# A small attention over sequences: channel sums and mixed values moved to TensorE, scores kept by lag

### What does this kernel compute?

```python
# S, B, H = 16, 256, 128;  NH, NKV = 16, 4;  HD = 8
qkv = jnp.einsum('sbh,oh->sbo', ln1, qkv_weight).reshape(S, B, NKV, (q_per_kv + 2) * HD)
...
scores = jnp.einsum('bgqsd,bgtd->bgqst', qb, kb) * scale
causal = jnp.tril(jnp.ones((S, S), bool))
scores = jnp.where(causal, scores, jnp.finfo(scores.dtype).min)
attn = jax.nn.softmax(scores, axis=-1)
ao = jnp.einsum('bgqst,bgtd->bgqsd', attn, vb)
...
proj = jnp.einsum('sbh,oh->sbo', ao, proj_weight)
h1 = hidden_states + proj
ln2 = _layer_norm(h1, ln2_weight, ln2_bias)
```

### Which lines change?

The products of a lag are made for all four groups into one buffer, groups 0 and 1 by GpSimd and 2 and 3 by VectorE, with two buffers for the 16 lags. In the loop of the scores they are written channel first, so that TensorE sums the 8 channels by 8 matrix products with the unit matrix into one bank; ScalarE takes the scaled sums out. Scores are kept by lag, maximum, subtraction and exponential are done lag by lag, and TensorE sums the exponentials. Products with the values are added up over the lags by TensorE in all eight banks; VectorE multiplies what it takes out of a bank by the reciprocal of the total. The last block has no scaling any more, and its TensorE loop is written out.

```diff
-        scores = core.sb("attn_scores", [P, TILES * HEADS, LAGS], ctx=ctx)
+        scores = core.sb("attn_scores", [P, LAGS, TILES * HEADS], ctx=ctx)
         mixed = core.sb("attn_mixed", [P, TILES, C], ctx=ctx)
-        products = core.sb("attn_products", [P, 2, TILES * PER * HD], ctx=ctx)
-        own = core.sb("attn_own_product", [P, TILES * PER * HD], ctx=ctx)
+        products = core.sb("attn_products", [P, 2, TILES * C], ctx=ctx)
...
+            first_of = lambda lag: 2 * lag * HEADS
+            of_lag = lambda lag: scores[:, lag, first_of(lag):]
+            POOL_GROUPS, DVE_GROUPS = (0, 1), (2, 3)
+
+            def score_products(eng, lag, groups):
                 count = TILES - 2 * lag
+                for g in groups:
+                    queries = by_group[:, 2 * lag:, g, 0:PER * HD].rearrange("p t (q d) -> p t q d", d=HD)
+                    keys = by_group[:, 0:count, g, PER * HD:(PER + 1) * HD].unsqueeze(2)
+                    out = products[:, lag % 2, :].rearrange("p (d t h) -> p t h d", d=HD, h=HEADS)
+                    last = eng.tensor_tensor(out[:, 0:count, g * PER:(g + 1) * PER, :], queries,
+                                             keys.broadcast_to([P, count, PER, HD]), ALU.mult)
+                return last
+
+            def value_products(eng, lag, groups):
                 count = TILES - 2 * lag
+                by_head = scores[:, lag, :].rearrange("p (t h) -> p t h", h=HEADS)
+                for g in groups:
+                    share_of = by_head[:, 2 * lag:, g * PER:(g + 1) * PER].unsqueeze(3)
+                    values = by_group[:, 0:count, g, (PER + 1) * HD:].unsqueeze(2)
+                    out = products[:, lag % 2, :].rearrange("p (t h d) -> p t h d", d=HD, h=HEADS)
+                    last = eng.tensor_tensor(out[:, 0:count, g * PER:(g + 1) * PER, :],
+                                             share_of.broadcast_to([P, count, PER, HD]),
+                                             values.broadcast_to([P, count, PER, HD]), ALU.mult)
+                return last
             @block.gpsimd
             def _(pool):
+                for lag in range(LAGS):
+                    if lag >= 2:
+                        pool.wait_ge(sums_up, lag - 1)
+                    score_products(pool, lag, POOL_GROUPS).then_inc(pool_products, 1)
+                for lag in range(LAGS):
+                    pool.wait_ge(exp_done, lag + 1)
+                    if lag >= 2:
+                        pool.wait_ge(values_added, lag - 1)
+                    value_products(pool, lag, POOL_GROUPS).then_inc(pool_values, 1)
...
             @block.scalar
             def _(act):
+                for lag in range(LAGS):
+                    act.wait_ge(sums_up, lag + 1)
+                    act.activation(of_lag(lag), core.bank[lag % 2][:, 0:(TILES - 2 * lag) * HEADS], ACT.Identity,
+                                   scale=SCALE).then_inc(scores_down, 1)
+                for lag in range(LAGS):
+                    act.wait_ge(shifted, lag + 1)
+                    act.activation(of_lag(lag), of_lag(lag), ACT.Exp).then_inc(exp_done, 1)
+
+            @block.tensor
+            def _(pe):
+                for lag in range(LAGS):
+                    columns = (TILES - 2 * lag) * HEADS
+                    pe.wait_ge(pool_products, lag + 1)
+                    pe.wait_ge(dve_products, lag + 1)
+                    if lag >= 2:
+                        pe.wait_ge(scores_down, lag - 1)
+                    by_channel = products[:, lag % 2, :].rearrange("p (d n) -> p d n", d=HD)
+                    for d in range(HD):
+                        last = pe.matmul(core.bank[lag % 2][:, 0:columns], core.ident[:], by_channel[:, d, 0:columns],
+                                         start=d == 0, stop=d == HD - 1)
+                    last.then_inc(sums_up, 1)
+                for lag in range(LAGS):
+                    pe.wait_ge(exp_done, lag + 1)
+                    last = pe.matmul(core.bank[0][:, first_of(lag):TILES * HEADS], core.ident[:], of_lag(lag),
+                                     start=lag == 0, stop=lag == LAGS - 1)
+                last.then_inc(total_up, 1)
+                for lag in range(LAGS):
+                    pe.wait_ge(pool_values, lag + 1)
+                    pe.wait_ge(dve_values, lag + 1)
+                    for b in range(PAIRS - 1, lag // 2 - 1, -1):
+                        if lag == 0 and b == 0:
+                            pe.wait_ge(share_ready, 1)
+                        low = max(PT * b, 2 * lag)
+                        columns = (PT * (b + 1) - low) * C
+                        last = pe.matmul(core.bank[b][:, PT * C - columns:PT * C], core.ident[:],
+                                         products[:, lag % 2, (low - 2 * lag) * C:(low - 2 * lag) * C + columns],
+                                         start=lag == 0, stop=lag == 2 * b + 1)
+                    last.then_inc(values_added, 1)
             @block.vector
             def _(dve):
+                def widen(lag):
+                    dve.wait_ge(scores_down, lag + 1)
+                    span = top[:, first_of(lag):]
+                    if lag == 0:
+                        dve.tensor_copy(span, of_lag(0))
                     else:
+                        dve.tensor_tensor(span, span, of_lag(lag), ALU.max)
+                    dve.drain()
+
+                def finish(b):
+                    dve.wait_ge(values_added, 2 * b + 2)
+                    shares = share[:].rearrange("p (t h) -> p t h", h=HEADS)
+                    for t in range(PT):
+                        dve.tensor_tensor(mixed[:, b * PT + t, :].rearrange("p (h d) -> p h d", d=HD),
+                                          core.bank[b][:, t * C:(t + 1) * C].rearrange("p (h d) -> p h d", d=HD),
+                                          shares[:, b * PT + t, :].unsqueeze(2).broadcast_to([P, HEADS, HD]), ALU.mult)
+
+                for lag in range(LAGS):
+                    if lag >= 2:
+                        dve.wait_ge(sums_up, lag - 1)
+                    score_products(dve, lag, DVE_GROUPS).then_inc(dve_products, 1)
+                    if lag >= 2:
+                        widen(lag - 2)
+                for lag in range(LAGS - 2, LAGS):
+                    widen(lag)
+                for lag in range(LAGS):
+                    dve.tensor_tensor(of_lag(lag), of_lag(lag), top[:, first_of(lag):],
+                                      ALU.subtract).then_inc(shifted, 1)
+                for lag in range(LAGS):
+                    if lag < 2:
+                        dve.wait_ge(exp_done, lag + 1)
                     else:
+                        if lag == 2:
+                            dve.wait_ge(total_up, 1)
+                            dve.reciprocal(share[:], core.bank[0][:])
+                            dve.drain()
+                            dve.sem_inc(share_ready, 1)
+                        dve.wait_ge(values_added, lag - 1)
+                    value_products(dve, lag, DVE_GROUPS).then_inc(dve_values, 1)
+                    if lag >= 4 and lag % 2 == 0:
+                        finish(lag // 2 - 2)
+                for b in range(PAIRS - 2, PAIRS):
+                    finish(b)
...
-            scaled = core.sb("attn_scaled", [P, PT, C], ctx=inner)
-            scaled_ready, scaled_turned = core.sem("attn_scaled_ready"), core.sem("attn_scaled_turned")
+            mix_turned = core.sem("attn_mix_turned")
             mix_t_ready = core.sem("attn_mix_t_ready")
             proj_up, proj_down = core.sem("attn_proj_up"), core.sem("attn_proj_down")
             block = inner.enter_context(nc.Block())
             @block.vector
             def _(dve):
-                share_rows = share[:].rearrange("p (t h) -> p t h", h=HEADS)
-
-                def scale(i):
-
-
-                    dve.wait_ge(scaled_turned, i)
-                    for t in range(PT):
-                        last = dve.tensor_tensor(scaled[:, t, :].rearrange("p (h d) -> p h d", d=HD),
-                                                 mixed[:, i * PT + t, :].rearrange("p (h d) -> p h d", d=HD),
-                                                 share_rows[:, i * PT + t, :].unsqueeze(2).broadcast_to([P, HEADS, HD]),
-                                                 ALU.mult)
-                    last.then_inc(scaled_ready, 1)
-
                 def pair(i, has_next):
                     dve.wait_ge(proj_up, i + 1)
                     h1 = core.normed[:, bass.ds(i * PT, PT), :]
@@ -1388,11 +1407,8 @@
                     dve.drain()
                     rows = lambda r: core.normed[:, i * PT + r, :]
                     ln2.norm.find_moments(dve, rows)
-                    if has_next:
-                        scale(i + 1)
                     ln2.dve_rows(dve, i, rows)
-                scale(0)
                 with dve.Fori(0, PAIRS - 1) as i:
                     pair(i, True)
                 pair(PAIRS - 1, False)
```

(44 more changed lines are left out.)

### Where does the old version spend its time?

How to read it: one execution, slowest core, us unless ns; L and a number is a source line. 1 busy time by engine, 2 the same in 40 slices (tenths; PEclk the granted TensorE clock), 3 DMA queues, 4 the chain that set the end, 5 groups by cost and what they waited for, 6 DMA issues and landing times. The chain is left out here.

```text
span 4547.7 us, 61531 instructions
## 1 busy us (share of the span) xinstructions
PE 3146.9 (69%) x17232; PEld 2211.5 (49%) x17233; DVE 2472.2 (54%) x6348; ACT 2046.0 (45%) x4587; POOL 1285.3 (28%) x1300
## 2 busy tenths in 40 slices
PE   3548975669547888878886888887392777600598
PEld 1116753449524566545553655555381555400476
DVE  5867855401356766477874454453123465599444
ACT  3436634316342888768884444442262333200132
POOL 1002211151312766366651000000524001155000
PEclk9779987779766999989998888887696566655599
DMA  1440011228310000000000000002482000000000
GB/s 32 76 76 5 5 55 43 82 65 221 105 32 20 1 1 0 1 20 1 0 1 17 1 0 0 0 0 64 123 222 62 2 0 0 2 0 0 20 0 19
DMA packets 143164, 156.24 MB, mean 34 GB/s; under 512 B 23657, under 2 KB 108858, under 8 KB 142618
## 3 DMA queue, kind: packets, MB, share of 16 engines
q1 hardware_dynamic: 128282, 131.28, 10.7%
q0 software_dynamic: 8192, 16.79, 1.2%
q10 hardware_dynamic: 6528, 6.29, 0.9%
HBM read 102.91 MB, written 39.87 MB: 31 GB/s over the span
## 5 line engine op out<-in xcount | busy, mean ns | idle before, releaser
L2556 POOL TENSOR_TENSOR local_size<-local_size,local_half_powers 128x8 f32<-128x8 f32 x128 | 256.3, 2002 | 200.6 <-DVE local_size L2622 196.6
L2260 PE MATMUL bank<-local_wqkv,local_shifted 128*128 128x512 f32 x384 | 211.5, 643 | 57.2 <-DVEq L2614 24.7
L107 POOL TENSOR_TENSOR branch_norm_shifted<-branch_norm_moments,eps 128x4 f32<-128x4 f32 x48 | 9.5, 198 | 840.0 <-DVE branch_norm_moments L100 839.9
L2065 DVE TENSOR_TENSOR ssm_mixer<-ssm_decay,bank 128x384 f32<-128x384 f32 x256 | 133.1, 551 | 201.7 <-PE bank L1727 177.4
L1111 DVE TENSOR_TENSOR moe_outs<-bank,moe_record 128x128 f32<-128x128 f32 x160 | 46.4, 291 | 332.1 <-PE bank L806 283.8
L886 ACT ACTIVATE moe_hid<-bank,moe_record 128x128 f32<-128x128 f32 x640 | 182.4, 369 | 93.3 <-PE bank L793 72.2
L1877 ACT ACTIVATE ssm_decay<-bank 128x384 f32<-128x384 f32 x256 | 120.0, 489 | 191.6 <-PE bank L1700 133.6
L927 POOL DMA_INDIRECT moe_found<-moe_sorted_outs,moe_slots x128 | 122.8, 959 | 262.7 <-DMA moe_sorted_outs<-moe_outs 189.5
L806 PE MATMUL bank<-moe_seconds,moe_hid 128*128 x1280 | 179.9, 286 | 14.7 <-issue 7.2
L2444 ACT ACTIVATE local_probs<-bank,local_peak 128x128 f32<-128x128 f32 x512 | 181.7, 379 | 9.8 <-issue 8.4
L793 PE MATMUL bank<-moe_rows_t,moe_record 128*128 128x128 f32 x1280 | 182.2, 289 | 0.0
(11 more groups left out here) (602 smaller groups left out, 9435.5 us busy)
## 6 DMA issues: line engine op xcount, KB each, us to landing
moe_record<-in_moe_records_dram SPq DMA_DIRECT2D x160, 322.0 KB
moe_sorted_rows<-moe_found SPq DMA_DIRECT2D x20, 512.0 KB, 6.1
moe_rows_in<-moe_sorted_rows SPq DMA_DIRECT2D x80, 128.0 KB
moe_sorted_outs<-moe_outs SPq DMA_DIRECT2D x80, 128.0 KB
rwkv_kept<-rwkv_keep SPq DMA_DIRECT2D x8, 768.0 KB, 13.7
rwkv_gate<-rwkv_kept SPq DMA_DIRECT2D x8, 512.0 KB, 3.6
moe_seconds<-in_moe_records_dram SPq DMA_DIRECT2D x16, 256.0 KB, 4.7
rwkv_values<-rwkv_sent_v ACTq DMA_DIRECT2D x16, 128.0 KB
```

The source lines that it names most:

```text
L2065: dve.tensor_tensor(mixer[:, slot, :], decay[:, u % 2, :], scored, ALU.mult).then_inc(mixer_done, 1)
L2260: pe.matmul(bank[:], shifted[:, at, t * P:(t + 1) * P], wqkv[:, part * INNER:(part + 1) * INNER], start=True, stop=True).then_inc(a_up, 1)
L2556: pool.tensor_tensor(part, part, half_powers[:], ALU.pow).then_inc(scaled, 1)
```

### How long did it take before?

| | |
|---|---|
| time, median of 3 runs | 4538.61 us (4535.66 to 4543.34) |
| profiled execution, its own time | 4549.51 us |
| its span | 4547.7 us |
| mean granted TensorE clock in it | 0.816 |

### What was expected?

VectorE was taken to bound the middle block: 221.6 us become 145 (scores 61, values 55 + 9, between them 12, waits 8), and the last block saves 2. The gain of 79 us gives 4460 us, range 4436 to 4492.

### Faster or slower?

| | before | after |
|---|---|---|
| median of 10 runs each | 4540.49 us (4516.47 to 4561.87) | 4456.98 us (4451.97 to 4482.95) |
| profiled execution: span | 4547.7 us | 4464.6 us |
| granted TensorE clock, mean | 0.816 | 0.839 |

What follows compares the result with a forecast made beforehand.

Steps and rivals of the forecast that it cites:

- VectorE as the limit: Attention's middle block before the change, 221.6 us: VectorE bounds it, GpSimd waits for it, TensorE does nothing there.
- The total: Whole kernel: 4538.6 us falls by 79 us to 4460; the middle block goes from 221.6 to 145 us.
- The term of the scores: Score loop of the middle block: 8.5 full lags at 7.1 us (4.4 + 2.2, maximum 0.55), 61 us.
- The price of a score product: Score loop: 1024 elements take VectorE 1.1 us alone; the two engines delay each other, so their times are added.
- wide stores: Score products written with channels 512 elements apart could take 2.5 times as long, 140 us for 56; kernel about 4544; slower 0.03.
- TensorE's share: Scores and values: 68 full matmuls of 512 columns in each, 0.64 us apiece at a high clock, 44 us, hidden.
- the clock to rise: TensorE in the middle block: clock rises once busy; at a low clock 74 us per half, some 20 us more in all.
- The term of the values: Value loop of the middle block: 8.5 full lags at 6.5 us, 55 us, and 9 us for the divided outputs.
- Softmax and last block: Between scores and values about 12 us; the last block loses its first scaling, 2 us gained.
- the 8 us for ends and waits: Middle block: some 8 us where TensorE waits for the shares or the ends drain.

Runs made afterwards that it cites:

- second comparison: The changed kernel, unaltered, measured once more beside the kernel before: 4481.3 us against 4551.4 us, ratio 0.9837.

### Why was the prediction right, and where its sum was off?

**The main cause.** The kernel became faster by 70 to 83 us (medians of two comparisons) because VectorE no longer does all the adding in the attention's middle block, which went from 222.6 to 152.9 us. The largest piece is the adding up of values over the lags: with it alone put back on VectorE, and the products split between the engines as before, the block took 190.1 us, so it is worth 37 us of the 69.7. With the sums over the channels alone put back in the same way it took 169.2 us: 16 us. No run put the old softmax back; by the stretches the remaining 16 us are mainly the new softmax's, which works lag by lag on elements that exist instead of passing over 8192 with each step waiting for the one before (29.2 us became 12.4 from the first subtraction until VectorE's value products began, and GpSimd's began 11 us before those).

**VectorE as the limit: right.** I named VectorE as what bounds the block before. It was busy for 205.7 of its 222.6 us.

**The total: right, the block partly by luck.** I forecast 4460 us, a gain of 79 us, of which 77 in this block; the medians gave 4457.0 and 83.5 us, but the block gave 69.7. My sum for it was 145 us, measured were 152.9. The 8 us too little in the block were covered in the first comparison by some 12 us in front of it that are no effect of the change: a second comparison gave 70.1 us.

**The term of the scores: mis-sized.** I said 61 us: 8.5 full lags at 7.1 us, 6.6 for the products and 0.55 for the maximum. Measured were 77.9, up to the first subtraction, and the 17 us between them have two sources. The maxima, with the copy that starts them, took VectorE 14.8 us where I had put some 5, because I priced them without GpSimd beside them: with GpSimd idle the 15 maxima took 6.2 us, beside it 12.5. And VectorE stood idle for 6.7 us, of which 3.1 waiting for TensorE's banks and 2.7 for scores to be taken out of them, where this term had no wait. The products, 58.5 us where I had put 56, were hardly off (some 2 us of the busy times overlap).

**The price of a score product: near the mark by luck.** I took 1.1 us for 1024 elements on VectorE, from a pass of the kernel before that wrote neighbouring elements, and added GpSimd's whole time for the blocking. But these products are stored 512 elements apart. With all of them on VectorE and GpSimd idle, one of 1024 elements took 1.8 us; stored side by side, with GpSimd busy, it took 3.4 us where it had taken 4.0. So 1.1 us was too little and a whole GpSimd time on top of 1.8 would have been too much: VectorE's products took 6.9 us for a full lag (58.5 / 8.5), near my 6.6. I had named wide stores only as the way to a slower kernel, at 2.5 times the price; they were neither free nor that dear.

The blocking shows in single lines. These are a copy of 512 elements beside GpSimd's products, with the GpSimd product that was running (the changed kernel), then the same copy without them (products on VectorE alone):

```profile
3995.62 3.43 POOL L1276 TENSOR_TENSOR attn_products<-attn_qkv 128x896 f32<-128x896 f32 x1
3997.06 2.27 DVE L1352 COPY attn_top<-attn_scores 128x512 f32<-128x512 f32 x1
```

```profile
4001.70 0.40 DVE L1347 COPY attn_top<-attn_scores 128x512 f32<-128x512 f32 x1
```

The Trainium skill, in its page SBUF — State Buffer, section Who interferes with whom, says that VectorE and GpSimd share one pair of ports, that a VectorE instruction with two inputs in SBUF contends with a GpSimd instruction that reads SBUF, and that a copy can contend too, each waiting for the other's whole instruction. By that rule a copy waits until a running product of GpSimd is done, and the trace agrees: 0.40 us became 2.27, and the copy ended at 3999.33 us, just behind the product's end at 3999.05. The same section says that a reduction never contends, and there too the trace agrees: in the kernel before a reduction of 1024 elements took 1.22 us at 3995.14 us, with GpSimd idle, and 1.22 us at 3999.93 us, beside a product of GpSimd.

**TensorE's share: priced too low.** I priced a product of 512 columns at 0.64 us, from the mean of a line's records, and found 44 us in each half, hidden. Each float32 product is two records. At full clock one product cost 0.87 us. TensorE was busy for 66.3 of the 77.9 us of the scores and for 60.9 of the 62.6 us of the values, and in the values it is the limit. The page FP8 and Floating Point Precision of the Trainium skill, section TensorE Precision Notes, gives true float32 as "4 passes through PE array"; no trace here shows passes, only the two records.

I expected the clock to rise once TensorE is busy, and it did. The loads of the unit matrix in the changed kernel show it, one for each record, 0.85 us apart at first, after 9.4 us in which TensorE had stood idle, then 0.43 (start, duration):

```profile
3983.72 0.33 PEld L1325 LDWEIGHTS bank<-attn_products,ident 128*128 128x128 f32 x1 [0.52 <-issue]
3984.57 0.33 PEld L1325 LDWEIGHTS bank<-attn_products,ident 128*128 128x128 f32 x1 [0.52 <-issue]
...
3987.63 0.19 PEld L1325 LDWEIGHTS bank<-attn_products,ident 128*128 128x128 f32 x1 [0.24 <-issue]
3988.06 0.19 PEld L1325 LDWEIGHTS bank<-attn_products,ident 128*128 128x128 f32 x1 [0.24 <-issue]
```

The granted clock was 0.93 over the scores and 1.00 over the values, that is 2.4 GHz for nearly all of both; over the 12.4 us between them it was 0.74. Had it stayed at 1.2 GHz, the products of the values would have needed about twice their 58.9 us, by the 0.85 and 0.43 us of a record: an estimate.

**The term of the values: the right size for the wrong reason.** I said 55 + 9 us from the products of two engines that delay each other; measured were 62.6 us. But VectorE was busy for only 42.7 us and GpSimd for 39.4; TensorE set the time. The products with the values were the cheaper ones (a mean of 1.08 us on VectorE against 1.91 for a score product): they are stored in neighbouring elements and read other operands, and they were blocked at other moments; which of these counts for how much was not separated.

**Softmax and last block: right.** About 12 us forecast between the halves, 12.4 measured; the 8 us for ends and waits did not appear here, since TensorE's first products with the values ran for 9.7 us without a gap while VectorE made the reciprocal; waits of nearly that size lay in the scores instead. 2 us were forecast for the last block, and what lies behind the block became 1.7 us shorter. Not all of that need be the scaling that is gone: with the same last block, but the sums or the values put back on VectorE, this part took 338.5 and 338.0 us, against 338.7 before and 337.0 in the changed kernel.

**What stays open.** In the scores VectorE (71 us) and TensorE (66 us) are so close that taking away half of TensorE's sums saved 4.6 us and taking GpSimd out saved 3.1 us. How much of VectorE's time is the wide store, how much the operands it reads and how much the blocking was not separated.

### What carries over to other kernels?

Work moved off the limiting engine is worth what that engine then does less of, not what the moved instructions took: 44 us of channel sums brought 16, because the engine got more, and dearer, products in return. Price a new layout on both sides of the buffer: here VectorE's products took about 14 us more with a step of 512 elements on the writing side, and TensorE's 60 us more with a step of 8 on the reading side. Price the small instructions beside a second engine too: 15 maxima took 12.5 us beside GpSimd and 6.2 without it. And before a product on TensorE is priced from a row, count the records that one product leaves.

### What did the runs show of the hardware?

A matrix product read its moving operand much more slowly with a step of 8 float32 elements: 256 records took 126.4 us instead of 66.3, at clocks of 0.96 and 0.93. The page SBUF — State Buffer of the Trainium skill, section Door 1: The DMA port swizzle, says that accesses which cross from one 16-byte line to the next pay a penalty. By that rule both steps here, 32 and 2048 bytes, should cost, and the trace agrees for TensorE's reads and, as far as it can be read beside a busy GpSimd, for VectorE's writes (a mean of 1.91 us with the step, 1.42 without). For GpSimd's writes it shows no such cost, since its mean was 1.77 us with the step and 1.81 without; but both are beside VectorE, and no run has GpSimd's score products alone.

Two engines that share the work of one kind of product can be slower than one: 64 score products took VectorE 62.4 us alone, and 32 of them took it 58.5 us while GpSimd made the other 32; the scores took 74.8 us with one engine and 77.9 with two.
